# The term N1A of the adapter table added on TensorE by identity passes, and the loads of W0, the indices and x of pairs 1 to 3 moved later

**Profiler page.** The page is one execution under the profiler, slowest core; times in us unless marked ns, Lnnn a source line. Parts: engine busy times, 40 slices in busy tenths (PEclk is TensorE's granted clock), DMA queues, the critical chain, the costliest instruction groups (busy, mean ns, idle before and its releaser), DMA issues.

```text
span 344.3 us, 7616 instructions
## 1 busy us (share of the span) xinstructions
PE 335.5 (97%) x1587; PEld 269.8 (78%) x1587; DVE 253.5 (74%) x501; ACT 229.7 (67%) x636; POOL 188.0 (55%) x284
## 2 busy tenths in 40 slices
PE   7899998999999999999999999999999999999995
PEld 7845556878888888888888888888888888888884
DVE  2689989977777777777777777676777777777644
ACT  1149746767777777777686867676767777766640
POOL 1207898746656565655555556565455645565420
PEclk9999999999999999999999999999999999999999
DMA  7996692999889878888998797979898889886532
GB/s 190 413 406 165 147 323 79 245 312 296 240 255 240 251 241 253 254 242 229 248 250 255 232 263 233 255 238 251 241 241 268 224 252 243 240 246 200 182 124 93
DMA packets 53523, 82.30 MB, mean 239 GB/s; under 512 B 22513, under 2 KB 23026, under 8 KB 52866
## 3 DMA queue, kind: packets, MB, share of 16 engines
q1 hardware_dynamic: 47904, 62.81, 62.2%
q0 software_dynamic: 5296, 18.91, 17.9%
q10 hardware_dynamic: 306, 0.39, 0.5%
HBM read 62.16 MB, written 19.92 MB: 238 GB/s over the span
## 4 chain that ended last, share of the span: by engine, by line
PE 81%; DVE 7%; DMA 7%; issue 1%; SPq 1%; ACT 1%; ACTq 1%; POOL 0%; DVEq 0%; POOLq 0%
PE bank L447 50%; PE bank L398 12%; PE bank L317 8%; PE bank L455 4%; PE bank L454 4%; DMA n_sb<-w3t 3%; DMA w_rows<-w,small_sb 3%; PE bank L380 2%; DVE u_table L627 2%; DVE x_hl L627 1%; DVE n L627 1%; DVE w_b L627 1%; DVE s_sb L732 1%; DVE l_hl L627 0%; DVE l_sb L756 0%
## 5 line engine op out<-in xcount | busy, mean ns | idle before, releaser
L447 PE MATMUL bank<-n,x_hl 128*128 128x512 f32 x768 | 189.6, 396 | 0.0
L447 PEld LDWEIGHTS bank<-n,x_hl 128*128 128x128 f32 x768 | 140.2, 189 | 28.5
L949 POOL TENSOR_TENSOR zs<-zw 128x128 f32<-128x128 f32 x64 | 45.0, 703 | 106.9 <-DVE zw L773 106.8
L783 DVE SCALAR_TENSOR_TENSOR out_sb<-s_sb,beta_cols,bank 128x512 f32<-128x512 f32 x63 | 46.9, 747 | 59.4 <-issue 41.6
L926 POOL DMA_INDIRECT r_sb<-r_table,r_at x64 | 66.9, 1046 | 9.8 <-issue 2.6
L398 PE MATMUL bank<-g_hl,l_hl 128*128 128x512 f32 x189 | 53.7, 393 | 0.0
L627 DVE TENSOR_TENSOR x_hl<-x_f,x_hl 128x512 fp32r<-128x512 f32 x64 | 51.1, 798 | 2.0 <-ACT x_hl L516 0.8
L499 ACT CAST w_b<-w_table 128x64 fp32r x128 | 24.4, 243 | 41.5 <-issue 41.5
L529 ACT CAST g_hl<-bank 128x512 fp32r<-128x512 f32 x64 | 37.2, 582 | 17.3 <-PE bank L455 17.0
L493 ACT CAST u_sb<-u_table 128x256 fp32r x128 | 45.4, 403 | 2.0 <-issue 1.7
L627 DVE TENSOR_TENSOR g_hl<-bank,g_hl 128x512 fp32r<-128x512 f32 (+1 forms) x65 | 43.8, 676 | 2.4 <-ACT g_hl L529 2.3
(11 more groups left out here) (119 smaller groups left out, 299.2 us busy)
## 6 DMA issues: line engine op xcount, KB each, us to landing
x_f<-xt SPq DMA_DIRECT2D x64, 256.0 KB, 3.7
s_sb<-sum_batch SPq DMA_DIRECT2D x128, 128.0 KB, 3.8
out<-out_sb SPq DMA_DIRECT2D x63, 256.0 KB, 4.5
w_f<-w_batch SPq DMA_DIRECT2D x32, 128.0 KB
w_batch<-w_rows SPq DMA_DIRECT2D x1, 1792.0 KB, 8.5
u_table<-wpt SPq DMA_DIRECT2D x2, 512.0 KB, 6.1
wbase_sb<-wbase SPq DMA_DIRECT2D x1, 1024.0 KB, 9.1
n_sb<-w3t SPq DMA_DIRECT2D x1, 1024.0 KB, 11.5
```

What stands on the lines that cost most here:

```text
L447: nc.tensor.matmul(g_ps[even][:, :], x_hl[j][:, k, xp, :], n13[:, k, np_, :], start=(k == 0 and xp == 0 and np_ == 0), stop=False)
L783: nc.vector.scalar_tensor_tensor(out_sb[slot], s_sb[slot][:, :], beta_cols[:, bass.ds(t, 1)], out_ps[even][:, :], ALU.mult, ALU.add).then_ ...
L949: nc.gpsimd.tensor_tensor(zs[even][:, :], zw[even][:, 0:128], zw[even][:, 128:256], ALU.add).then_inc(zs_ready, 1)
```

**Timings so far.**

- time, median of 3 runs: 346.67 us (346.41 to 346.92)
- the profiled execution, its own time: 346.24 us
- its span: 344.3 us
- TensorE (PE) busy: 335.5 us, 97% of the span
- VectorE (DVE) busy: 253.5 us, 74%
- ScalarE (ACT) busy: 229.7 us, 67%
- GpSimd (POOL) busy: 188.0 us, 55%
- granted TensorE clock: 1.00
- the chain that ended last: PE 81%, DVE 7%, DMA 7%

**Computes.**

```python
x = x + L0(x, itok_B_0_7, weights, bias=fside)   # w = weights[subject]; einsum('bct,bcd->bdt', x, w) + bias[subject]
x = x + L1(x, ..., itok_B_0_3)                   # x W_base^T + (((x Wt^T) A_e^T) B_e^T Wp^T) * scaling_e
x = x + L2(x, itok_B_1_198, weights)             # einsum('bct,bcd->bdt', x, weights[condition])
x = x + L3(x, W, A, Bm, scalings, itok_B_0_6)    # x W^T + ((x A_a^T) B_a^T) * scaling_a
```

**Change tried.** U is no longer completed on VectorE. Before, VectorE added N1A (in pg_f) to each of the four banks of P Q A and wrote the sum to SBUF, from where ScalarE and VectorE split it. Now N1A is split into high and low parts, and TensorE adds both to each bank by products with an identity matrix; ScalarE and VectorE split U from PSUM. The scratch buffer u_f is gone, and two pieces of x_hl hold the parts of N1A until x of pair 3 needs them. ScalarE's loads of W0 and of the adapter indices are issued once the second half of Wp has landed (the indices first), and SyncE's loads of x of pairs 1 to 3 once the first rows of W2 have been stored and fetched again. The correction of the W2 rows and their store come ahead of the low parts of the R table. The picks of the sums and z of pair 1 stand elsewhere in the order of VectorE, ScalarE and TensorE.

```diff
--- before.py
+++ after.py
@@ -87,6 +87,7 @@
         pt_hl = sb("pt_hl", [128, T], f32r)
         qa_sb = sb("qa_sb", [128, E1, E3 * RK])
         ident_r = sb("ident_r", [128, E1 * RK], f32r)
+        ident_full = sb("ident_full", [128, 128], f32r)
         qat_sb = sb("qat_sb", [E1 * RK, E3 * RK])
         pg_f = sb("pg_f", [128, KT, RANKS])
         p_hl = sb("p_hl", [128, 2, KT, E1 * RK], f32r)
@@ -167,7 +168,7 @@
         bwt_sb = in_u_table(4352, KT, E1 * RK)
         a3t_sb = in_u_table(4608, KT, E3 * RK)
         q_sb = in_u_table(5120, KT, 2, E1 * RK)
-        u_f = s_sb
+        n1a_hi, n1a_lo = x_hl_all[:, GP - 1, :, 0, :], x_hl_all[:, GP - 1, :, 1, :]
         qa_hi, qa_lo = g_all[:, 1, 0, :], g_all[:, 1, 1, :]
         qn_hi, qn_lo = g_all[0:E1 * RK, 0, 0, :], g_all[0:E1 * RK, 0, 1, :]
         q3_sb, qn_sb = out_all[:, 0, :], out_all[:, 1, :]
@@ -199,10 +200,11 @@
         r_hi_ready, r_lo_ready = sem("r_hi_ready"), sem("r_lo_ready")
         pt_done, pt_hi_ready, pt_ready = sem("pt_done"), sem("pt_hi_ready"), sem("pt_ready")
         qa_hi_ready, qa_lo_ready, ident_r_ready = sem("qa_hi_ready"), sem("qa_lo_ready"), sem("ident_r_ready")
-        u_done, u_f_ready, u_hi_ready = sem("u_done"), sem("u_f_ready"), sem("u_hi_ready")
+        u_done, u_lo_ready, u_hi_ready = sem("u_done"), sem("u_lo_ready"), sem("u_hi_ready")
         n13_done, n13_hi_ready, n13_ready = sem("n13_done"), sem("n13_hi_ready"), sem("n13_ready")
         pg_done, pg_f_ready, p_hi_ready, p_ready = sem("pg_done"), sem("pg_f_ready"), sem("p_hi_ready"), sem("p_ready")
         u_table_ready = sem("u_table_ready")
+        n1a_hi_ready, n1a_ready = sem("n1a_hi_ready"), sem("n1a_ready")
         v_done, v_ready, own_a_ready = sem("v_done"), sem("v_ready"), sem("own_a_ready")
         pick_e_ready, picked_done, pick_a_ready = sem("pick_e_ready"), sem("picked_done"), sem("pick_a_ready")
         sum_done, sum_ready, sum_stored = sem("sum_done"), sem("sum_ready"), sem("sum_stored")
@@ -262,15 +264,16 @@
                 sp.dma_start(r_table[RANKS * hl:RANKS * hl + E1 * RK, :], qn_part.bitcast(f32)).then_inc(table_stored, 16)
                 sp.dma_start(r_table[RANKS * hl + E1 * RK:RANKS * hl + RANKS, :], q3_part.bitcast(f32)).then_inc(table_stored, 16)
 
-            for j in range(GP):
-                fetch_x(j, j)
+            fetch_x(0, 0)
             store_r_table(0, r_hi_ready, qn_hi, q3_hi)
-            store_r_table(1, r_lo_ready, qn_lo, q3_lo)
             sp.wait_ge(w2_plus_i, 1)
             sp.dma_start(w2_batch[0:FIRST, :], w2_rows[0:FIRST, :]).then_inc(w2_first_stored, 16)
+            store_r_table(1, r_lo_ready, qn_lo, q3_lo)
             sp.wait_ge(w2_first_stored, 16)
             for h in range(2):
                 fetch_w2(h, h)
+            for j in range(1, GP):
+                fetch_x(j, j)
             for t in range(GP, GP + 2):
                 sp.wait_ge(x_ready, t - GP + 1)
                 fetch_x(t, t - GP)
@@ -355,7 +358,7 @@
             accumulate(bank[6][:, :], lambda k: a1t_sb[:, k, :], lambda k: wt_sb[:, k, :]).then_inc(pt_done, 1)
 
             def n13_product(m):
-                need(pe, u_f_ready, m)
+                need(pe, u_lo_ready, m)
                 accumulate(bank[m][:, :], lambda k: wbase_sb[:, k, cols(m)], lambda k: n3_sb[:, k, :]).then_inc(n13_done, 1)
 
             pe.wait_ge(n1_ready, 1)
@@ -370,7 +373,14 @@
             pe.wait_ge(qa_lo_ready, 1)
             for m in range(KT):
                 nc.tensor.matmul(bank[U_BANK[m]][:, :], pt_hl[:, cols(m)], qa_hi, start=True, stop=False)
-                nc.tensor.matmul(bank[U_BANK[m]][:, :], pt_hl[:, cols(m)], qa_lo, start=False, stop=True).then_inc(u_done, 1)
+                nc.tensor.matmul(bank[U_BANK[m]][:, :], pt_hl[:, cols(m)], qa_lo, start=False, stop=False)
+                if m == 0:
+                    pe.wait_ge(n1a_ready, 1)
+                for n1a in (n1a_hi, n1a_lo):
+                    last = nc.tensor.matmul(bank[U_BANK[m]][:, :], ident_full[:, :],
+                                            n1a[:, m, :].rearrange("p (o c) -> p o c", o=1).to_broadcast([128, E1, E3 * RK]),
+                                            start=False, stop=(n1a is n1a_lo))
+                last.then_inc(u_done, 1)
             def channel_products(h, parity, part):
                 need(pe, w0_ready, 2 * GP * h + GP * (part + 1))
                 if part == 0:
@@ -404,7 +414,7 @@
             n13_product(3)
             pe.wait_ge(n13_ready, 1)
             z_product(0, 0, 0)
-            pe.wait_ge(u_f_ready, KT)
+            pe.wait_ge(u_lo_ready, KT)
             channel_products(0, 0, 0)
             pe.wait_ge(pg_f_ready, 2)
             accumulate(bank[4][:, 0:RANKS], lambda k: ones[:, :], lambda k: pg_f[:, k, :]).then_inc(v_done, 1)
@@ -426,6 +436,7 @@
                     pe.wait_ge(n13_ready, k + 1)
                     for part in range(2):
                         nc.tensor.matmul(bank[7][:, :], ones_r[:, :], n13[:, k, part, :], start=(k == 0 and part == 0), stop=False)
+                picked_coupling()
                 nc.tensor.matmul(bank[7][:, :], pick_e[0:64, :], qn_sb[0:64, :], start=False, stop=False)
                 pe.wait_ge(pick_a_ready, 1)
                 nc.tensor.matmul(bank[7][:, :], pick_a[:, :], q3_sb, start=False, stop=True).then_inc(sum_done, 1)
@@ -447,7 +458,6 @@
                             nc.tensor.matmul(g_ps[even][:, :], x_hl[j][:, k, xp, :], n13[:, k, np_, :],
                                              start=(k == 0 and xp == 0 and np_ == 0), stop=False)
                     if isinstance(h, int) and t == 0:
-                        picked_coupling()
                         channel_products(0, 0, 1)
                     need(pe, r_loaded[parity * GP + j], 16 * group_use(h, parity))
                     need(pe, z_ready, t + 1)
@@ -475,9 +485,6 @@
         @block.scalar
         def _(act):
             act.dma_start(subj_i[:, :], subjects).then_inc(loaded["subjects"], 16)
-            for copy in range(2):
-                act.dma_start(w0_f[64 * copy:64 * copy + 64, :, :], w0t).then_inc(loaded["w0"], 16)
-            act.dma_start(adapters_sb[:, :, :], adapters.to_broadcast([128, 2, B])).then_inc(loaded["adapters"], 16)
 
             def load_subjects(h, j):
                 return nc.values_load_multi_w_load_instructions(
@@ -535,18 +542,24 @@
 
             act.wait_ge(ones_ready, 1)
             nc.scalar.copy(ones_r[:, :], ones[:, :]).then_inc(ones_r_ready, 1)
+            act.wait_ge(wpt_loaded[1], 16)
+            act.dma_start(adapters_sb[:, :, :], adapters.to_broadcast([128, 2, B])).then_inc(loaded["adapters"], 16)
+            for copy in range(2):
+                act.dma_start(w0_f[64 * copy:64 * copy + 64, :, :], w0t).then_inc(loaded["w0"], 16)
             act.wait_ge(loaded["subjects"], 16)
             first_subjects = [load_subjects(0, j) for j in range(GP)]
             second_subjects = [load_subjects(1, j) for j in range(GP)]
             act.wait_ge(const_ready, 4)
             for half in range(2):
                 rows = slice(64 * half, 64 * half + 64)
-                last = nc.scalar.copy(ident_r[rows, :], ident[rows, rows])
-            last.then_inc(ident_r_ready, 1)
+                nc.scalar.copy(ident_r[rows, :], ident[rows, rows])
+            nc.scalar.copy(ident_full[:, :], ident[:, :]).then_inc(ident_r_ready, 1)
             act.wait_ge(qa_ready, 2)
             nc.scalar.copy(qa_hi, qa_sb[:, :, :].rearrange("p e c -> p (e c)")).then_inc(qa_hi_ready, 1)
             act.wait_ge(combo_ready, 1)
             first_combos = [load_combos(t) for t in range(2)]
+            act.wait_ge(pg_f_ready, 1)
+            nc.scalar.copy(n1a_hi, pg_f[:, :, E1 * RK:]).then_inc(n1a_hi_ready, 1)
             act.wait_ge(w0_f_ready, 1)
             nc.scalar.copy(w0_table[:, :, :], w0_f).then_inc(w0_hi_ready, 1)
             act.wait_ge(q3_ready, 1)
@@ -572,19 +585,20 @@
                         p_hl[:, hl, k, :].rearrange("p (o e r) -> p o e r", o=1, e=E1).to_broadcast([128, E3, E1, RK])
                     ).then_inc(u_table_ready, 1)
 
+            for m in range(KT):
+                act.wait_ge(u_done, m + 1)
+                nc.scalar.copy(u_table[:, :, m, 0, RK:RB].rearrange("p (a e) r -> p e a r", e=E1),
+                               bank[U_BANK[m]][:, :].rearrange("p (e a r) -> p e a r", e=E1, r=RK)).then_inc(u_hi_ready, 1)
             act.wait_ge(p_hi_ready, 1)
             spread_p(0)
-            for m in range(KT):
-                act.wait_ge(u_f_ready, m + 1)
-                nc.scalar.copy(u_table[:, :, m, 0, RK:RB].rearrange("p (a e) r -> p e a r", e=E1),
-                               u_f[m][:, :].rearrange("p (e a r) -> p e a r", e=E1, r=RK)).then_inc(u_hi_ready, 1)
             act.wait_ge(p_ready, 1)
             spread_p(1)
             n13_high(1)
             w2_high(0, 0)
             n13_high(2)
             x_high(1, 1, 1)
```

(60 more changed lines are left out.)

**After the run.** New time over old: 1.0064, so slower.

| | before | after |
|---|---|---|
| median of 7 executions each | 346.05 us (345.57 to 346.92) | 348.37 us (347.52 to 349.83) |
| ratio | | 1.0064, 95% interval 1.0044 to 1.0084: slower by 2.2 us (1.5 to 2.9) |
| the profiled execution: its time, its span | 346.24 us, 344.3 us | 347.75 us, 345.8 us |
| TensorE, VectorE, ScalarE busy | 335.5, 253.5, 229.7 us | 336.0, 250.6, 229.3 us |

A forecast was written before the change was run, and what follows sets the result against it. TensorE was taken to set the pace from about 13 us. Passes cost 1.87 us, closed stops give back 1.89 and small stops 0.6, summing to -0.6 us: 346.1 us, range 345.0 to 347.4.

The forecast's parts named there:

- The way to the slower side: Moved picks and late indices put new stops in place of old ones; only 1 us closes, 347.6 us; slower: chance 0.20.
- The price of the passes: TensorE, behind the U products: eight added passes of 512 columns at 0.23 us, 1.87 us, move all following products later.
- VectorE's relief: Four U additions leave VectorE, lows of U read PSUM; VectorE should be 3 us or more ahead at the first pairs.
- the terms of 1.89 and 0.6 us: TensorE's stops at the first pairs close: 0.46, 0.89 and 0.54 us; small stops around column sums and first pair, 0.6 us.
- the steady part carries everything to the end: Behind 62 us TensorE sets the pace, so the summed change of -0.6 us reaches the kernel's end.
- the moved loads save nothing: Later W0 and index loads save nothing at 12.84 us, as their bytes still travel before WBASE and W3 have landed.

**Why the prediction was wrong.**

It forecast 346.1 us, a gain of 0.6 us by the sum 1.87 - 1.89 - 0.6; measured were 348.37 us against 346.05, slower by 2.2 us (1.5 to 2.9). The way to the slower side that it had named, moved picks and late indices that put new stops in place of the old ones, is in part what came, with 347.6 us also short of the measured time.

**The main cause is the N1A part, more than the loads.** With all loads where they were before, the kernel that adds N1A by passes, with the new order of the picks, was still 1.7 us slower than before (1.1 to 2.3); the moved loads without that part cost 1.0 us (0.4 to 1.7). The two sum to more than the whole and their intervals overlap, so that the first is the larger is likely and not certain. The traces show where the N1A part costs. The passes put 1.85 us in front of the N13 products, and up to the third pair closed stops give back only 0.89 us of it: 0.96 us is left, the same with the loads moved (42.26 us for that stretch) and put back (42.26 us), against 41.30 before. And 0.65 to 0.73 us arises behind the last matmuls.

**The price of the passes was right.** Eight passes at 0.23 us were forecast at 1.87 us, and the N13 products started 2.09 us later (31.56 against 29.47), 0.24 us of which was there ahead of them. Leaving the passes out of the changed kernel won only 0.7 us by the times, because the first bank of U is now released behind two engines' work instead of one addition, and TensorE waited 1.11 us for it. The passes hide that wait, so neither half of the change can be had at its single price.

**VectorE's relief was right.** The low halves of U took 0.62 us each from PSUM, against a mean of 1.45 us from SBUF, and VectorE ran dry for 2.87 us where it had been behind before. But PSUM as the source is not shown to be the reason: before, the four took from 0.68 to 1.97 us, and the one of 0.68 us, at 35.5 us, fell into an indirect DMA of GpSimd (35.21 to 36.48), while GpSimd was at products of W2's rows beside the others; in the changed kernel GpSimd had no such product from 30.05 to 33.04 us, and the low halves ran from 30.25 to 33.32. The Trainium skill, page "SBUF — State Buffer", section "Who interferes with whom", says that a VectorE instruction with two SBUF inputs contends with a GpSimd instruction that reads SBUF, and that one with at most one SBUF input, outside the two-port modes, does not. The traces agree: in the changed kernel the low half of x, both inputs in SBUF, took 1.41 us beside such a product (at 33.24 us), and a low half of N13 from PSUM took 0.68 us beside one (at 38.49 us).

**The step that failed is that the stops close for good, the terms of 1.89 and 0.6 us.** Of three stops, two closed (0.46 us, and 4.49 us shortened to 3.60). The third, 0.54 us for the channel products' l_sb, grew by 0.20 us. And where 0.6 us more was hoped for, around the column sums, a stop of 1.09 us appeared: TensorE's last sum product waited for pick_a. The moved order had put it on VectorE behind the low half of z of pair 1, which waited 1.55 us for ScalarE. So the stretch from the product with WT to the third pair took 42.26 us, where 41.30 had been and 40.7 were forecast. Putting pick_a ahead, one swap of two instructions, took the stretch to 41.26 us and the kernel from 1.0064 to 1.0036 of before. With all loads back the same swap took the stretch from 42.26 to 41.33 us and the kernel only from 1.0050 to 1.0040, as more was lost behind the third pair. The prediction had the diff's new order before it and put no term for it into its sum.

**That the steady part carries everything to the end was wrong.** In the changed kernel TensorE gains 0.43 us from the third pair to its last products, 0.30 of it by a stop at 77 us that closes. In the kernel with all loads back and pick_a first it loses 0.57 us there. VectorE waits near 74 us for the sums that come back from DRAM, as it did before (2.2 us, up to 73.59); it now goes on at 74.35 us in the changed kernel and at 74.43 in the other. The sums are stored later in both, at 57.1 and 55.97 us against 55.16, which fits in its direction, but not in its size. In the changed kernel TensorE did not stop for it; in the other 0.77 us of stops followed at 76 and 77.8 us, where before there was one of 0.30.

**The end of the kernel had no term at all.** From the start of its last matmuls the changed kernel needed 4.88 us to its end, against 4.15, which is half of the 1.5 us between the two profiled executions. This end was 4.74 us or more in all nine traces of kernels built on the changed one, whatever else was undone in them, and 4.15 and 4.16 us in the two traces without its N1A part. In the changed kernel 0.34 us of the 0.73 is VectorE, whose last two instructions begin 1.10 us after the start of TensorE's last group, and not 0.76 us. The instructions of TensorE and VectorE there are the same, and why VectorE starts later stays open. The other 0.39 us is the last store, and its packet records point to a packet with which instructions are loaded (the last section); no run tests it.

**That the moved loads save nothing held for the whole, but not for its reason; that they cost nothing was wrong.** The prediction said that W0 and the indices would save nothing at the product with W_base, which started at 12.84 us before. It started at 11.35 us in the changed kernel, 1.5 us earlier, and at 12.47 with all loads back. The lead was lost again at the products with W3, which stopped for 1.29 us for the late indices, and at WT, which landed at 20.31 us, after they were done. WT landed between 19.2 and 20.0 us in the traces of four other kernels with the same loads moved, and at 19.57 and 20.31 us in two with the same loads put back, so a single trace does not give the price of that stop.

Alone the moved loads cost 1.0 us (0.4 to 1.7). In the trace of that kernel GpSimd starts its products of W2's rows 1.6 us earlier, one VectorE instruction for the low half of the R table takes 1.53 us beside them and not 0.68, and the first z product of TensorE waits 0.65 us for x. In the changed kernel VectorE has slack at that place. Issuing W0 and the indices early again did not help (348.81 us against 346.14). So the loads' share in the changed kernel lies between 0 and 1 us by these figures and is not settled, nor is the wide spread of some of these kernels, such as 346.3 to 350.8 us with the old order of picks, whose profile fell on the shortest execution. A kernel with both the loads and the order of the picks put back, and only N1A changed, was not run.

**What to carry to other kernels.**

Work moved to the engine that sets the pace costs its full length at once, while the stops that it should close must each be followed to the next thing that releases them: here one moved behind pick_a, one behind l_sb, and with pick_a mended more came back behind a load of sums. When a diff also changes the order of an engine's list, write down for each moved instruction what the one ahead of it waits for: one z_lo ahead of pick_a cost 1.0 us up to the third pair, and between 0.3 and 1.0 us of the kernel's time. A load that nobody waits for can still be placed badly: the indices ahead of the second half of Wp made the first products with Wp start 2.7 us later, and rows that arrived earlier started an engine that slowed another. And compare the last microseconds of two kernels too, where their code is the same: here they held half of the difference.

**What the runs showed of the hardware.**

TensorE's granted clock fell inside the kernel in some executions. In the kernel with ScalarE's loads back TensorE had stopped for 1.10 us at 50.5 us, waiting for pick_a, and 0.27 us at 52.8. Then the windows (us, busy time of each engine, PEclk, DMA share, GB/s) show half the clock, the 1.2 GHz level, from about 53.4 to 56.8 us:

```profile
50.00:53.00 3.00, 1.67 (x4) 0.30 (x2) 2.97 (x4) 0.33 (x2) 2.84 (x3) 1.00 0.30 87
53.00:54.00 1.00, 0.95 (x6) 0.98 (x7) 1.00 (x1) 0.89 (x2) 0.92 (x2) 0.68 0.00 0
54.00:55.00 1.00, 1.00 (x4) 0.86 (x4) 1.00 (x2) 0.55 (x2) 1.00 (x1) 0.50 0.00 0
55.00:56.00 1.00, 1.00 (x4) 0.75 (x3) 1.00 (x1) 0.98 (x3) 1.00 (x2) 0.50 0.00 0
56.00:57.00 1.00, 1.00 (x4) 0.77 (x3) 1.00 (x4) 0.66 (x4) 0.13 (x1) 0.62 0.00 0
```

The timeline of the same trace has the twelve products in it:

```profile
54.20 4.13 PE L458 MATMUL bank<-n,x_hl 128*128 128x512 f32 x12
```

They took 4.13 us where they take 2.96 at the full clock: 1.17 us. The Trainium skill, page "TensorE: Matmul & The Clock Gate", section "What's actually happening", tabulates two states of this clock, 1.2 and 2.4 GHz. The trace agrees: the full slices have 0.50 or 1.00, and only the slices in which it changes lie between. The kernel with the indices first of all had the same from 55.6 to 59.0 us, behind a wait of 1.11 us for pick_a, and another from 7.8 to 11.2 us, which began in its stop of 3.15 us for Wp; with pick_a first as well the early one came too, from 8.5 to 11.9 us, behind a stop of 1.91 us. A stop of TensorE can thus cost more than its length. It does not always: the changed kernel stopped for 1.09 us at the same place and kept the full clock, and what decides is not shown. The profiled executions of the kernel before and of the changed kernel had no such stretch ahead of their last matmuls, so the 1.5 us between those two do not contain it. Nor does the clock order the seven executions of the changed kernel: the two with the lowest mean clock (0.991 and 0.992) took 347.96 and 348.37 us, the two longest, 349.83 and 349.09 us, had 0.995 and 1.000.

The end of the kernel goes with a packet of the profile's instruction queue (q14, 8 KB). In the kernel before and in the one with the loads alone it starts 3.2 us ahead of the last matmul group, and the last packet of the store starts 3.3 us behind that group's start. In the nine kernels built on the changed one the instruction packet starts 1.8 to 1.9 us behind the group's start, beside the last store, and takes 0.57 to 0.83 us. The last store packets of 1 KB then start 42 ns apart, one after the other, and the very last 3.9 to 4.2 us behind the group's start, in each trace 1.5 to 1.6 us after the instruction packet has ended. This fits a store whose last packets queue behind the instruction packet; that the one causes the other is read from the times alone, and no run moved that packet by itself.
